# A four-layer hybrid block on one core: recurrence parted behind its scan, an up product ahead of the down products, other unread products at the beginning

## The chip, the cores and the metric

The kernel runs on one core of one Trainium2 chip. The metric is the device time of one execution in microseconds (us). Three executions of the kernel before took 451.08, 451.56 and 452.63 us; their median is 451.56. The core has TensorE (matrix products), VectorE, ScalarE and GpSimd (element by element), and SyncE, which only issues transfers. Each engine works through its own list of instructions in order; semaphores order the lists among each other.

## The reference, cut to what matters

The input x is 8 batches of 256 steps of 256 numbers. Four residual layers follow each other, each with a layer norm in front:

```python
x = x + recurrence(layernorm(x))   # 32 complex states per batch, h = A*h + B*x, y = Re(C*h) + D*x
x = x + ffn(layernorm(x))          # up, gate: 256 -> 1024 with ternary weights; silu(up)*gate; down: 1024 -> 256
x = x + attention(layernorm(x))    # 16 heads of 16, causal, softmax
x = x + ffn(layernorm(x))          # the same weights again
```

A ternary weight is sign(W) * (|W| > scale/2) times scale, where scale is the mean of |W| over the whole matrix. So no product of the feed-forward layer can start before the sum over a whole weight matrix is known.

## The kernel before, in words

**Tiling.** One batch is one unit of work: 256 steps are two tiles of 128 partitions. In the program the four layers have numbers: norm 0 is that of the recurrence, norm 1 and feed-forward 0 come next, norm 2 is that of attention, norm 3 and feed-forward 1 come last. `moments(m, q, src)` (L719) takes mean and variance on VectorE, GpSimd makes the reciprocal root with a power (`norm_rstd`, L375 to L383), `normalise` (L729) applies both on VectorE, `transpose_norm` on TensorE turns the result and ScalarE copies it out of the accumulators; for norms 1 and 3 `low` (L736) adds the float16 low part on VectorE.

**Feed-forward.** `up_gate` (L1127) makes 8 products k = 0 to 7 (even k up, odd k gate), each of 8 matmuls, in a ring of three accumulator banks `ffn_ps[k % 3]`. For a pair u = k // 2, ScalarE takes the tanh, VectorE makes the gated up (`up1`, L773) and the hidden tile (`hid`, L778), ScalarE rounds it to float16 (`hid_hi`), and GpSimd makes the low part (`hid_lo`, L398). `down` (L1150) multiplies both by the down weights; its first matmul waits for three of the four low parts and its seventh pair for the last. `ffn_residual` (L781) adds the result to x.

**Attention.** `scores` (L1180) makes logits only for the row maxima (`row_max`, L824), in four groups of heads; `logits_t` (L1216) makes them again, transposed; ScalarE takes the exponential, GpSimd masks the diagonal blocks (`mask`, L418 to L426), `weigh_v` multiplies by v. Queries and keys are cut in three bfloat16 parts (`part0`, `rest1`, `part1`, `part2`, L807 to L823), which transfers stack for the next batch. `normalise_heads` divides by the row sums, `project_out` and `residual3` end the layer.

**Recurrence.** VectorE turns the inputs by a phase, adds (L747 to L751), runs a scan along the steps (L753), and turns the states back with two products of 64 partitions, both of whose inputs lie in SBUF (L755, L756). `output_map` multiplies by C, and `residual1` (L758) adds the skip from GpSimd.

**The order of the work** is written out by hand for each engine. Two opening stages (`first_trip`, `second_trip`) are followed by seven trips, b = 1 to 7. A trip holds attention of batch b, the end of feed-forward 0 of batch b + 1, feed-forward 1 of batch b - 1 and the recurrence of batch b + 2, and begins the moments of norm 0 of batch b + 3. Trips 1 to 4 are alike. Trip 5 has no batch b + 3 (no `load`), trip 6 has no recurrence either (no `rec`), and trip 7 is a shorter one. On VectorE, the recurrence stands whole between `row_max(b, 2)` and `ffn_residual(0, b + 1)`. On TensorE, after `scores(b, 2)`, both `down(0, b + 1)` stand ahead of the first product of feed-forward 1.

**The beginning.** The weights' absolute sums are made on ScalarE (L586), summed over partitions by TensorE (`total`, L1275), and turned to a threshold by VectorE (`threshold`, L908). `stay_busy(n)` (L1260) issues n matmuls of 512 columns whose result nobody reads. `output_map(0)` stands ahead of `total(0)`.

Of the kernel before, what the change touches and what calls it, by code (L numbers as in the profile page):

```python
# [5 lines left out]
def hybrid_block_kernel(nc, x, nu, theta, b_maps, c_maps, dvec,  # L6
# [16 lines left out]
    P = 128  # L23
# [4 lines left out]
    NE = FE // P  # L28
# [22 lines left out]
    with ctx:  # L51
# [658 lines left out]
        def _(dve):  # L710
# [30 lines left out]

            def recurrence(q):

                dve.wait_ge(s_bu, q + 1)

                lo, hi = slice(0, 2 * NST), slice(2 * NST, P)
                v.scalar_tensor_tensor(rec[lo, 0], att_side[lo, 0:T], col[lo, 5:6], cos_t[lo, :], ALU.mult, ALU.mult)  # L747
                v.scalar_tensor_tensor(rec[lo, 1], att_side[hi, 0:T], col[lo, 12:13], sin_t[lo, :], ALU.mult,
                                       ALU.mult).then_inc(s_rot, 1)
                dve.wait_ge(s_rot, q * 2 + 1)  # L750
                v.tensor_tensor(rec[lo, 2], rec[lo, 0], rec[lo, 1], ALU.add).then_inc(s_rot, 1)  # L751
                dve.wait_ge(s_rot, q * 2 + 2)
                v.tensor_tensor_scan(rec[lo, 3], decay[lo, :], rec[lo, 2], 0.0, ALU.mult, ALU.add).then_inc(s_rec, 1)  # L753
                dve.wait_ge(s_rec, q * 2 + 1)
                v.tensor_tensor(rec_o[lo, :], rec[lo, 3], rot_out[lo, 0], ALU.mult)  # L755
                v.tensor_tensor(rec_o[hi, :], rec[lo, 3], rot_out[lo, 1], ALU.mult).then_inc(s_rec, 1)  # L756

            def residual1(q):  # L758
# [250 lines left out]
            def trip(b, rec=True, load=True):  # L1009
# [9 lines left out]
                if rec:  # L1019
                    recurrence(b + 2)  # L1020
                dve.wait_ge(s_xbo, b + 1)
                ffn_residual(0, b + 1, x1, x2)
                dve.wait_ge(s_res[0], b + 2)
                moments(2, b + 1, x2)
                normalise(2, b + 1, x2)
                row_max(b, 3)
                max_parts(b)
                if rec:
                    residual1(b + 2)
                hidden(1, b - 1, (0,))  # L1030
                if rec:
                    moments(1, b + 2, x1)
                hidden(1, b - 1, (1,))
                if rec:
# [7 lines left out]
                hidden(1, b - 1, (5,))  # L1042
                part1(b + 1)
                if load:
                    dve.wait_ge(s_x, b * 16 + 64)
                    moments(0, b + 3, xin)
                hidden(1, b - 1, (6,))
                part2(b + 1)
                hidden(1, b - 1, (7,))
                normalise_heads(b, 0)  # L1050
# [50 lines left out]
        def _(pe):  # L1101
# [157 lines left out]

            def stay_busy(n):  # L1260

                for _ in range(n):
                    t_.matmul(att_ps[:, 2, :].rearrange("p (h k) -> p h k", h=HG), ident_b[:, :],
                              ident_b[:, :].unsqueeze(1).to_broadcast([P, HG, P]), start=True, stop=True)
# [5 lines left out]
            input_maps(0)  # L1270
            stay_busy(8)

            def total(m):
                pe.wait_ge(s_abs, m + 1)
                t_.matmul(att_ps[:, m, 0:1], ones[:, :], wsum[:, m:m + 1], start=True, stop=True).then_inc(s_tot, 1)  # L1275

            output_map(0)
            total(0)
            stay_busy(9)
            total(1)  # L1280
            stay_busy(5)
            transpose_norm(1, 0)
            total(2)

            def first_trip():
# [54 lines left out]
            def trip(b, odd, rec=True):  # L1340
# [11 lines left out]
                scores(b, 2, odd)  # L1352
                pe.wait_ge(s_hi[3], b)
                pe.wait_ge(s_lo[3], b)
                down(0, b + 1, 0)
                down(0, b + 1, 1)
                up_gate(1, b - 1, (0,))
                scores(b, 3, odd)
# [113 lines left out]
```

## Time and profile before

The profiled execution took 452.1 us, of which 450.4 lie between its first and its last instruction (the span). Cut at the points where VectorE begins the moments of norm 3, it has these stages:

| stage | from, to (us) | length (us) |
|---|---|---|
| beginning, up to the first up product | 0 to 26.43 | 26.43 |
| first and second opening stage | 26.43 to 115.04 | 88.61 |
| trip 1 | 115.04 to 162.93 | 47.89 |
| trips 2, 3, 4 | 162.93 to 305.22 | 47.44, 47.43, 47.42 |
| trip 5 | 305.22 to 351.77 | 46.55 |
| trip 6 | 351.77 to 395.77 | 44.00 |
| trip 7 and the last feed-forward | 395.77 to 450.40 | 54.63 |

Over the span TensorE is busy 384.8 us (85%), VectorE 355.5 (79%), GpSimd 201.9 (45%) and ScalarE 178.3 (40%). The mean granted clock of TensorE is 0.973 of its full 2.4 GHz; it lies below in three places: from 15 to 22 us, around 77 to 84 and around 90 to 94. To read it: a busy share says nothing of who waits for whom in a trip. For that one follows a trip in the timelines, where the bracket behind an instruction tells how long its engine was idle before it and which instruction ended that.

### The profile page before, as it was taken

The page shows a single profiled execution, that of the slowest core. Times are in us where ns is not written, and L with a number is a line of the kernel's source. Part 1 is how long each engine was busy: PE and PEld are TensorE (multiplying, and loading weights), DVE is VectorE, ACT ScalarE, POOL GpSimd, SP SyncE. Part 2 cuts the span into 40 slices and gives each one's busy share as a digit, 9 for nine tenths or more (in the row PEclk, how much of TensorE's full clock was granted, in tenths as well). Part 3 has the DMA queues.
Part 4 walks back from the last instruction along what each step waited for, and adds up shares of the span by engine and source line. Part 5 has one row for each costly group of instructions (what it writes and reads, how often), then busy time and mean ns, then how long its engine had stood idle before and what let it go on. Part 6 is the DMA issues. An engine that isn't in the chain of part 4 may idle for free.

```text
span 450.4 us, 8742 instructions
## 1 busy us (share of the span) xinstructions
PE 384.8 (85%) x3182; PEld 288.8 (64%) x3182; DVE 355.5 (79%) x673; ACT 178.3 (40%) x295; POOL 201.9 (45%) x261
## 2 busy tenths in 40 slices
PE   6658875688999898989998999899999879877795
PEld 2346554465777687758775877577767667655473
DVE  7797688767888988898989897889888866885443
ACT  3853231054327431562238133823273226316322
POOL 5238226027415762294428551675064424523413
PEclk9699999789999999999999999999999999999899
DMA  6800092019002910091009300650047003600000
GB/s 195 295 1 1 25 127 38 1 36 119 14 0 47 100 48 0 14 125 52 0 2 110 53 23 2 84 62 18 1 63 82 25 1 57 87 25 3 1 25 23
DMA packets 23075, 22.39 MB, mean 50 GB/s; under 512 B 2947, under 2 KB 22531, under 8 KB 23043
## 3 DMA queue, kind: packets, MB, share of 16 engines
q1 hardware_dynamic: 23046, 21.99, 29.7%
q8 instruction: 19, 0.31, 0.3%
q14 instruction: 10, 0.08, 0.1%
HBM read 7.08 MB, written 2.10 MB: 20 GB/s over the span
## 4 chain that ended last, share of the span: by engine, by line
DVE 41%; PE 29%; issue 13%; POOL 9%; ACT 6%; DVEq 1%; DMA 1%; POOLq 0%; ACTq 0%; SPq 0%
PE ffn_side L1159 7%; PE ffn_ps L1145 6%; DVE nmax L828 5%; DVE stats L721 4%; DVE h L732 4%; DVE up L773 4%; PE att_side L1256 3%; DVE nmax L831 3%; ACT pexp L564 3%; POOL rstd L382 3%; PE att_ps L1176 3%; PE att_ps L1169 2%; DVE hid L778 2%; POOL pexp L425 2%; POOL hid_lo L398 2%
## 5 line engine op out<-in xcount | busy, mean ns | idle before, releaser
L398 POOL TENSOR_TENSOR hid_lo<-hid,hid_hi 128x512 f16<-128x512 f32 x64 | 75.0, 1176 | 60.3 <-ACT hid_hi L537 60.2
L532 ACT ACTIVATE th<-ffn_ps,k_tanh 128x512 f32<-128x512 f32 x64 | 44.2, 691 | 89.5 <-PE ffn_ps L1145 89.5
L1159 PE MATMUL ffn_side<-wd_q,hid_hi 128*128 128x256 f16 x256 | 59.6, 279 | 9.7 <-POOL hid_lo L398 9.7
L425 POOL TENSOR_SCALAR_AFFINE_SELECT pexp<-pexp 128x512 f32<-128x512 f32 x64 | 53.9, 869 | 30.3 <-ACT pexp L564 30.3
L379 POOL TENSOR_SCALAR vs<-mv 128x2 f32<-128x2 f32 x32 | 6.5, 202 | 128.5 <-DVE mv L726 128.1
L1159 PE MATMUL ffn_side<-wd_q,hid_lo 128*128 128x256 f16 x256 | 59.3, 278 | 0.0
L773 DVE SCALAR_TENSOR_TENSOR up<-th,ffn_ps 128x512 f32<-128x512 f32 x64 | 43.5, 679 | 19.0 <-ACT th L532 14.2
L537 ACT CAST hid_hi<-hid 128x512 f16<-128x512 f32 x64 | 40.0, 624 | 39.6 <-DVE hid L778 33.8
L564 ACT ACTIVATE pexp<-att_ps 128x1024 f32<-128x1024 f32 x64 | 48.9, 827 | 5.0 <-PE att_ps L1225 4.8
L778 DVE SCALAR_TENSOR_TENSOR hid<-up,ffn_ps 128x512 f32<-128x512 f32 x64 | 43.6, 682 | 5.7 <-PE ffn_ps L1145 3.3
L828 DVE TENSOR_REDUCE nmax<-att_ps 128x4 f32<-128x1024 f32 x32 | 38.8, 1212 | 2.2 <-PE att_ps L1193 2.1
L1159 PEld LDWEIGHTS ffn_side<-wd_q,hid_hi 128*128 128x128 f16 x256 | 25.6, 100 | 16.7 <-POOL hid_lo L398 6.7
L1145 PE MATMUL ffn_ps<-h1T_hi,wu_q 128*128 128x256 f16 x128 | 30.5, 278 | 6.4 <-DVE up L773 4.7
L732 DVE TENSOR_SCALAR h<-x,mv,rstd 128x256 f32<-128x256 f32 x48 | 23.5, 532 | 13.4 <-POOL rstd L382 13.4
L1145 PE MATMUL ffn_ps<-h1T_hi,wg_q 128*128 128x256 f16 x128 | 30.0, 275 | 1.2 <-DVE up L773 1.2
L1145 PE MATMUL ffn_ps<-h1T_lo,wu_q 128*128 128x256 f16 x128 | 30.4, 277 | 0.0
L1145 PE MATMUL ffn_ps<-h3T_hi,wu_q 128*128 128x256 f16 x128 | 29.7, 273 | 0.7 <-DVE h3T_lo L739 0.4
L1145 PE MATMUL ffn_ps<-h3T_hi,wg_q 128*128 128x256 f16 x128 | 29.7, 273 | 0.6 <-DVE up L773 0.6
L1145 PE MATMUL ffn_ps<-h1T_lo,wg_q 128*128 128x256 f16 x128 | 29.8, 274 | 0.0
L1145 PE MATMUL ffn_ps<-h3T_lo,wu_q 128*128 128x256 f16 x128 | 29.7, 272 | 0.0
L1145 PE MATMUL ffn_ps<-h3T_lo,wg_q 128*128 128x256 f16 x128 | 29.6, 272 | 0.0
L1159 PEld LDWEIGHTS ffn_side<-wd_q,hid_lo 128*128 128x128 f16 x256 | 25.6, 100 | 3.6 <-issue 0.3
(173 smaller groups left out, 856.5 us busy)
## 6 DMA issues: line engine op xcount, KB each, us to landing
w_f<-parts SPq DMA_DIRECT2D x48, 128.0 KB, 4.8
q_even<-parts SPq DMA_DIRECT2D x24, 128.0 KB, 4.2
k_even<-parts SPq DMA_DIRECT2D x24, 128.0 KB, 5.5
xin<-in_x SPq DMA_DIRECT2D x8, 256.0 KB, 2.7
out<-x SPq DMA_DIRECT2D x8, 256.0 KB, 2.2
w_f<-in_w_up SPq DMA_DIRECT2D x1, 1024.0 KB, 8.3
w_f<-in_w_gate SPq DMA_DIRECT2D x1, 1024.0 KB, 10.5
w_f<-in_w_down SPq DMA_DIRECT2D x1, 1024.0 KB, 13.0
```

Source lines behind the costliest of these rows:

```text
L398: g.tensor_tensor(hid_lo[:, 2 * u:2 * u + 2], hid[:, u % 2], hid_hi[:, 2 * u:2 * u + 2], ALU.subtract).then_inc(s_hlo[f], 1)
L425: g.affine_select(out=blocks, in_=blocks, compare_op=ALU.is_ge, fill=0.0, base=0, pattern=[[0, HG], [1, P]], channel_multiplier=-1).then_i ...
L532: a.activation(th[:, u % 2], ffn_ps[2 * u % 3][:, :], ACT.Tanh, scale=k_tanh[:, 0:1]).then_inc(s_th[f], 1)
L537: a.copy(hid_hi[:, 2 * u:2 * u + 2], hid[:, u % 2]).then_inc(s_hhi[f], 1)
L564: a.activation(pexp[:, k % 2, c0:c1], src, ACT.Exp).then_inc(s_exp, 1)
L721: ins = v.bn_stats(stats[:, m, t], src[:, t])
L732: ins = v.tensor_scalar(h[m][:, t], src[:, t], mv[:, m, t, 0:1], rstd[:, m, t:t + 1], ALU.subtract, ALU.mult)
L773: v.scalar_tensor_tensor(up1[:, u % 2], th[:, u % 2], 1.0, ffn_ps[k % 3][:, :], ALU.add, ALU.mult).then_inc(s_up1[f], 1)
L778: v.scalar_tensor_tensor(hid[:, u % 2], up1[:, u % 2], KHID, ffn_ps[k % 3][:, :], ALU.mult, ALU.mult).then_inc(s_hid[f], 1)
L828: v.tensor_reduce(nmax[:, 1, hs], att_ps[:, 0:2, :].rearrange("p a (h k) -> p (a h) k", k=T), AX.X, ALU.max, negate=True).then_inc(s_max, 1)
L1145: ins = t_.matmul(ffn_ps[k % 3][:, e % 2], (wu_q, wg_q)[j][:, c, e * P:(e + 1) * P], src[:, c], start=(c == 0 and part == 0), stop=(c == K ...
L1159: ins = t_.matmul(ffn_side[:, t * D:(t + 1) * D], src[:, e, t * P:(t + 1) * P], wd_q[:, e], start=(e == 0 and part == 0), stop=(e == NE - ...
```

## The change

On VectorE, the recurrence is cut in two functions: `states` (phase, sum, scan) and `rotate_back` (the two products behind the scan). In the trips, `rotate_back` now stands behind the moments of norm 2 instead of ahead of the residual. The moments of norm 1 stand directly behind `residual1`, ahead of the hidden tiles 0 and 1 of feed-forward 1. The last hidden tiles 6 and 7 and `part2` are drawn together, and the moments of norm 0 come behind them. On TensorE, the first up product of feed-forward 1 goes ahead of the two down products; its waits for the copies of norm 3 are those inside `up_gate`, and it waits for the gated up that frees its bank. In the beginning, the numbers of unread products change, `total(0)` goes ahead of `output_map(0)`, and six unread products into `ffn_ps[2]` are put in front of the first up product. In the opening stages `recurrence` still calls both halves.

```diff
--- before.py
+++ after.py
@@ -739,7 +739,7 @@
                 v.tensor_tensor(hT_lo[m][:, :, :], side[m][:, :].rearrange("p (k t) -> p k t", k=KD),
                                 hT_hi[m][:, :, :], ALU.subtract).then_inc(s_lo[m], 1)
 
-            def recurrence(q):
+            def states(q):
 
                 dve.wait_ge(s_bu, q + 1)
 
@@ -751,9 +751,16 @@
                 v.tensor_tensor(rec[lo, 2], rec[lo, 0], rec[lo, 1], ALU.add).then_inc(s_rot, 1)
                 dve.wait_ge(s_rot, q * 2 + 2)
                 v.tensor_tensor_scan(rec[lo, 3], decay[lo, :], rec[lo, 2], 0.0, ALU.mult, ALU.add).then_inc(s_rec, 1)
+
+            def rotate_back(q):
+                lo, hi = slice(0, 2 * NST), slice(2 * NST, P)
                 dve.wait_ge(s_rec, q * 2 + 1)
                 v.tensor_tensor(rec_o[lo, :], rec[lo, 3], rot_out[lo, 0], ALU.mult)
                 v.tensor_tensor(rec_o[hi, :], rec[lo, 3], rot_out[lo, 1], ALU.mult).then_inc(s_rec, 1)
+
+            def recurrence(q):
+                states(q)
+                rotate_back(q)
 
             def residual1(q):
                 dve.wait_ge(s_xd, q * TT + TT)
@@ -1017,20 +1024,20 @@
                 hidden(0, b + 1, (6, 7))
                 row_max(b, 2)
                 if rec:
-                    recurrence(b + 2)
+                    states(b + 2)
                 dve.wait_ge(s_xbo, b + 1)
                 ffn_residual(0, b + 1, x1, x2)
                 dve.wait_ge(s_res[0], b + 2)
                 moments(2, b + 1, x2)
+                if rec:
+                    rotate_back(b + 2)
                 normalise(2, b + 1, x2)
                 row_max(b, 3)
                 max_parts(b)
                 if rec:
                     residual1(b + 2)
-                hidden(1, b - 1, (0,))
-                if rec:
                     moments(1, b + 2, x1)
-                hidden(1, b - 1, (1,))
+                hidden(1, b - 1, (0, 1))
                 if rec:
                     normalise(1, b + 2, x1)
                 hidden(1, b - 1, (2, 3))
@@ -1041,12 +1048,11 @@
                 rest1(b + 1)
                 hidden(1, b - 1, (5,))
                 part1(b + 1)
+                hidden(1, b - 1, (6, 7))
+                part2(b + 1)
                 if load:
                     dve.wait_ge(s_x, b * 16 + 64)
                     moments(0, b + 3, xin)
-                hidden(1, b - 1, (6,))
-                part2(b + 1)
-                hidden(1, b - 1, (7,))
                 normalise_heads(b, 0)
                 normalise_heads(b, 1)
                 if rec:
@@ -1257,10 +1263,11 @@
                                         start=(c == 0), stop=(c == KD - 1))
                 ins.then_inc(s_wo, 1)
 
-            def stay_busy(n):
+            def stay_busy(n, bank=None):
 
                 for _ in range(n):
-                    t_.matmul(att_ps[:, 2, :].rearrange("p (h k) -> p h k", h=HG), ident_b[:, :],
+                    out = att_ps[:, 2, :] if bank is None else bank[:, :, :].rearrange("p a t -> p (a t)")
+                    t_.matmul(out.rearrange("p (h k) -> p h k", h=HG), ident_b[:, :],
                               ident_b[:, :].unsqueeze(1).to_broadcast([P, HG, P]), start=True, stop=True)
 
             pe.wait_ge(s_const, 2)
@@ -1268,19 +1275,21 @@
             transpose_norm(0, 0)
             pe.wait_ge(s_maps, 16 * len(maps))
             input_maps(0)
-            stay_busy(8)
+            stay_busy(11)
 
             def total(m):
                 pe.wait_ge(s_abs, m + 1)
                 t_.matmul(att_ps[:, m, 0:1], ones[:, :], wsum[:, m:m + 1], start=True, stop=True).then_inc(s_tot, 1)
 
+            total(0)
+            stay_busy(5)
             output_map(0)
-            total(0)
-            stay_busy(9)
+            stay_busy(8)
             total(1)
-            stay_busy(5)
+            stay_busy(12)
             transpose_norm(1, 0)
             total(2)
+            stay_busy(6, ffn_ps[2])
 
             def first_trip():
                 up_gate(0, 0, range(0, 4), fresh=True)
@@ -1350,11 +1359,10 @@
                 if rec:
                     input_maps(b + 2)
                 scores(b, 2, odd)
-                pe.wait_ge(s_hi[3], b)
-                pe.wait_ge(s_lo[3], b)
+                pe.wait_ge(s_up1[0], b * (NE // 2) + 2 * (NE // 2))
+                up_gate(1, b - 1, (0,))
                 down(0, b + 1, 0)
                 down(0, b + 1, 1)
-                up_gate(1, b - 1, (0,))
                 scores(b, 3, odd)
                 up_gate(1, b - 1, (1, 2))
                 transpose_norm(2, b + 1)
```

## Rows read from the trace of the kernel before

**Rows 1.** Busy time by stage: us, each engine's busy us (instructions), clock, DMA; one trip.

```profile
210.37:257.80 47.43, 44.26 (x392) 34.63 (x391) 41.80 (x80) 20.01 (x34) 24.18 (x30) 1.00 0.32 45
```

**Rows 2.** Timeline of TensorE, same trip: start, duration, operation, [idle before, what ended it].

```profile
220.67 0.28 PE L1159 MATMUL ffn_side<-wd_q,hid_hi 128*128 128x256 f16 x1 [0.43 <-POOL hid_lo L398]
...
222.75 0.27 PE L1159 MATMUL ffn_side<-wd_q,hid_lo 128*128 128x256 f16 x1
...
227.27 0.66 PE L1108 MATMUL ffn_side<-ident,h 128*128 128x128 f32 x4 [0.52 <-DVE h L732]
...
234.34 0.27 PE L1145 MATMUL ffn_ps<-h3T_lo,wu_q 128*128 128x256 f16 x1
...
235.17 0.63 PE L1108 MATMUL ffn_side<-ident,h 128*128 128x128 f32 x4 [0.56 <-DVE h L732]
...
244.68 0.28 PE L1145 MATMUL ffn_ps<-h1T_hi,wu_q 128*128 128x256 f16 x1 [1.11 <-DVE up L773]
```

**Rows 3.** Timeline of VectorE, same trip.

```profile
222.55 0.42 DVE L755 TENSOR_TENSOR rec_o<-rec,rot_out 64x256 f32<-64x256 f32 x1
...
223.43 0.75 DVE L783 SCALAR_TENSOR_TENSOR x<-ffn_side,k_down,x 128x512 f32<-128x512 f32 x1
...
226.48 0.74 DVE L732 TENSOR_SCALAR h<-x,mv,rstd 128x256 f32<-128x256 f32 x2 [1.16 <-POOL rstd L382]
...
242.79 0.74 DVE L721 BATCH_NORM_STATS2 stats<-xin 128x6 f32<-128x256 f32 x2
...
243.94 0.69 DVE L773 SCALAR_TENSOR_TENSOR up<-th,ffn_ps 128x512 f32<-128x512 f32 x1
...
244.54 1.22 DVE L822 TENSOR_TENSOR parts<-qk_r,parts 128x1024 bf16<-128x1024 f32 x1
```

**Rows 4.** Timeline of GpSimd, same trip.

```profile
225.75 0.69 POOL L382 TENSOR_TENSOR rstd<-vs,expo 128x2 f32<-128x2 f32 x1
...
244.54 2.30 POOL L425 TENSOR_SCALAR_AFFINE_SELECT pexp<-pexp 128x512 f32<-128x512 f32 x2 [0.59 <-ACT pexp L564]
```

**Rows 5.** Timeline in trip 6: last down product and the residual add behind it.

```profile
365.48 0.27 PE L1159 MATMUL ffn_side<-wd_q,hid_lo 128*128 128x256 f16 x1
...
365.87 0.75 DVE L783 SCALAR_TENSOR_TENSOR x<-ffn_side,k_down,x 128x512 f32<-128x512 f32 x1 [2.68 <-PE ffn_side L1159]
```

**Rows 6.** Timeline of the beginning, all engines.

```profile
10.81 1.89 PE L1263 MATMUL att_ps<-ident_b 128*128 128x512 bf16 x8
...
14.10 0.19 ACT L586 ACTIVATION_READ_ACCUMULATOR absw<-w_f 128x1 f32 x1
...
16.16 2.08 PE L1123 MATMUL att_side<-c_w,rec_o 128*128 128x256 f32 x4 [3.46 <-DVE rec_o L756]
...
16.18 1.41 POOL L394 TENSOR_TENSOR xd<-xd,xin 128x256 f32<-128x256 f32 x2 [5.64 <-DVE rec_o L756]
...
18.49 0.16 DVE L911 TENSOR_SCALAR wscale<-att_ps 128x1 f32<-128x1 f32 x1 [2.39 <-PE att_ps L1275]
...
19.60 0.68 DVE L761 TENSOR_TENSOR x<-att_side,xd 128x512 f32<-128x512 f32 x1
...
22.19 1.08 POOL L382 TENSOR_TENSOR rstd<-vs,expo 128x2 f32<-128x2 f32 x1
...
24.10 0.66 PE L1108 MATMUL ffn_side<-ident,h 128*128 128x128 f32 x4 [0.60 <-DVE h L732]
```

**Rows 7.** Timeline of VectorE and GpSimd in trip 5: third part, last masks.

```profile
338.11 1.64 DVE L822 TENSOR_TENSOR parts<-qk_r,parts 128x1024 bf16<-128x1024 f32 x1
...
339.26 1.57 POOL L425 TENSOR_SCALAR_AFFINE_SELECT pexp<-pexp 128x512 f32<-128x512 f32 x2 [0.59 <-ACT pexp L564]
```

**Rows 8.** Timeline of TensorE in the second opening stage: two pauses.

```profile
64.01 0.63 PE L1108 MATMUL att_side<-ident,h 128*128 128x128 f32 x4 [2.61 <-DVE h L732]
...
76.68 0.38 PE L1189 MATMUL att_ps<-causal,ident_b 128*128 128x256 bf16 x1 [2.93 <-DVE nmax L828]
```

**Rows 9.** Busy time by stage, rest of the second opening stage.

```profile
75.40:115.04 39.64, 30.33 (x224) 21.21 (x225) 27.42 (x53) 11.51 (x19) 13.51 (x20) 0.87 0.41 55
```

## Prediction

> **What bounds the kernel now.** I read the busy table by stage first, cut where the third residual add ends a trip, then the timelines of VectorE, TensorE and GpSimd in one trip, then the beginning. Trips 1 to 4 are alike; in the one shown TensorE is busy 44.26 of 47.43 us and VectorE 41.80 [rows 1]. First, second and third norm are norms 0, 1 and 2 of the program. No engine is the bound alone: the trip is a ring of hand-overs, and what counts is which wait lies on it. The reader should follow it so. VectorE makes the last hidden tile, GpSimd its low part; for that TensorE stops a second time in the down products (0.43 us before 220.67) and issues the last at 222.75 [rows 2]. VectorE adds the residual at 223.43 and has the third norm's moments 1.16 us before 226.48; in those 1.16 us it waits for GpSimd's power [rows 3, 4]. TensorE waits for that norm until 227.27, then issues without a stop to 234.34, and waits again for the second norm until 235.17 [rows 2]. From there logits, exponentials and masks follow each other; the last two masks end at 244.54 + 2.30 = 246.84 [rows 4]. What follows on TensorE (last value products, v, down, output projection) has no stop and ends the trip. One more stop, 1.11 us before 244.68, waits for a gated up that VectorE makes at 243.94 [rows 2, 3], but the masks end later, so this stop alone ends nothing.
>
> **The change, term by term.** All sums are made against the profiled execution: its span is 450.4 us, with 1.7 us around it 452.1, which is 0.54 above the median 451.56.
>
> *Up product ahead of the down products (trips 1 to 6).* Matmuls of this shape are 0.109 us apart (20 down products from 220.67 to 222.75, both ends counted) [rows 2]; 8 of them are 0.87 us. They now lie in front of the down products, where TensorE would stop for low parts. The last stop, 220.67, is set by GpSimd, so the last down product still goes at 222.75; the 0.87 us behind it disappear. But they bring TensorE only sooner to the norm at 227.27, for which it waits already. Direct gain 0; if the inserted product overran the stop, it would cost at most 0.87 - 0.43 = 0.44.
>
> *Recurrence parted.* The two products that rotate back take 223.43 - 222.55 = 0.88 us [rows 3] and stand ahead of the residual add, for which the down products are long issued. From the last down product to this add, where VectorE really waits for it, 365.87 - 365.48 = 0.39 us pass [rows 5]; the add can start at 222.75 + 0.39 = 223.14, not at 222.55. So 0.29 of the 0.88 are won; what is late next is the down product. The moments then end at 226.48 - 1.16 - 0.29 = 225.03, and the two products run until 225.91, in the very time in which GpSimd does variance and power. If these do not disturb each other, the norm starts 1.16 later, at 226.19, 0.29 earlier than now. But they do, I think: a power that takes 0.69 us in the trip [rows 4] took 1.08 at 22.19, beside VectorE's quantising products, which read two SBUF tensors [rows 6]; and two masks take 2.30 us beside the third bfloat16 part (1.22 us, also two SBUF tensors) [rows 3, 4], 1.57 where half of that part is past [rows 7]. I let the power start when the second product ends: 225.91 + 0.69 + 0.04 = 226.64, 0.16 later than now. If the variance too waits until both products are through, the whole 1.16 begins there: 227.07, 0.59 later. So: between -0.29 and +0.59, taken +0.16, nearest to the 22.19 row, where the variance slipped through and the power waited.
> The Trainium skill ("SBUF — State Buffer", "Who interferes with whom") says that a VectorE instruction with two SBUF inputs and a GpSimd instruction that reads SBUF exclude each other for a whole instruction, the first comer winning. By that rule the norm starts 0.16 to 0.59 later, against this change; the rows above agree in kind, and their sizes are used here.
>
> *What this does to TensorE.* From 227.27 to 234.34 + 0.11 = 234.45 it has no stop [rows 2], so with the norm 0.16 late it is free at 234.61.
>
> *Second norm's moments beside their residual.* The moments move ahead of one gated up (0.60 us from one such operation to the next, 243.94 to 244.54 [rows 3]), so GpSimd's power for this norm comes about 0.6 earlier, and the wait for it is filled by up and hidden tile. TensorE's wait before 235.17 is then no longer for the norm: it transposes at 234.61, 0.56 sooner. The next lateness is TensorE's own queue. The up that moved behind the moments is wanted by TensorE's third gate product a good 0.2 us after it is made by this reckoning; if it slips, that costs up to 0.3. Bounds of this gain: 235.17 - 234.45 + 0.29 = 1.01 (no interference) and 0.13 (norm at 227.07). Exponentials and masks hang on these logits and move by the same amount.
>
> *Parts and masks.* The first norm's moments leave the place between the second bfloat16 part and the gated up, so this up starts at 242.79 instead of 243.94; the 1.11 us stop on TensorE goes. The third part follows an up (0.60) and a hidden tile (taken as 0.8, with its wait for that up): start 242.79 + 1.40 = 244.19, end 245.41, where it ended at 244.54 + 1.22 = 245.76 [rows 3]. The two masks end 246.84 - 245.76 = 1.08 after it, so 0.35 sooner. Nothing if masks and part do not exclude each other. The moments now end about 246.4, just before the masks free GpSimd for that norm's power; no cost.
> Trips 1 to 4: 0.56 + 0.35 = 0.91 each, 3.64 together (bounds 4 x 0.13 = 0.5 and 4 x 1.36 = 5.4). Trip 5 has no such moments; there the third part only moves behind one hidden tile: it starts at 338.11 + 0.8, runs 1.22, ends at 340.13 instead of 339.75, and the masks with it 0.38 later [rows 7]. Trip 5: 0.56 - 0.38 = +0.18. Trip 6 has the same order without a recurrence: -0.38.
>
> *Beginning.* Today the first weight's total stands behind the output map: VectorE waits 2.39 us for it, until 18.49, though the sum was there at 14.29 [rows 6]. The total goes ahead; VectorE goes on at 16.10, and after 19.60 - 18.49 = 1.11 us of its own stands before the first residual at 17.21. What is late next: the skip on GpSimd, 16.18 + 1.41 = 17.59 [rows 6]; and if its second add takes turns with the quantising product (half of 1.22, so 0.61 as an estimate), 18.2. With 0.06 to the add: residual at 17.65 to 18.26 instead of 19.60, gain 1.95 to 1.34, the latter taken, as two inputs meet again. The added unread products are 0.236 us each at full clock (1.89 / 8): 11 of them end at 13.4, then a pause of 1 us to the total, 5 more to about 16. A pause of 2.61 us did not bring the clock down [rows 8], so TensorE enters the output map at full clock; the 2.08 us at 16.16 were at half [rows 6]. Map (half of 2.08), 8, a total (about 0.4) and 12 end at 16.16 + 1.04 + 1.89 + 0.4 + 2.83 = 22.3, before the second norm's transposes (24.10 - 1.34 = 22.76). The 6 later ones fill a wait. The first trips wait for nothing fixed in time, so the gain is kept.
>
> Sum: 3.64 + 0.18 - 0.38 + 1.34 = 4.78. 452.1 - 4.78 = 447.3 for an execution like the profiled one; from the median, **446.8 us**.
>
> **Rivals.**
> 1. *No interference* at the power and in the beginning: trips 1.01 + 0.35 = 1.36 each, 5.4; trip 5 +0.6, trip 6 -0.38, beginning 1.95: 7.6, so 444.0. For it: the two products use half the partitions and are short. Against: the 22.19 row.
> 2. *Full exclusion*, variance and power both behind the products: 0.13 + 0.35 = 0.48 each, 1.9; trip 5 -0.25, trip 6 -0.38, beginning 1.34: 2.6, so 449.0. For it: VectorE issues the second product right behind the first. It is also what the rule of the Trainium skill above ("SBUF — State Buffer", "Who interferes with whom") gives at its strictest.
> 3. *The beginning does not pay*: TensorE is cold there in spite of the 16 products, each takes up to twice 0.236, the 5 delay the map to about 17, and 20 more in front of the transposes (some still cold) end near 24.7, 0.6 later than now: 4.78 - 1.34 - 0.6 = 2.8, so 448.7.
> 4. *The trips do not pay*: another hand-over in the ring takes the norm's place (the up behind the moments, or the masks); only the beginning is left: 450.2.
> 5. *Slower: TensorE's clock falls in the trips.* Its wait ahead of the third norm grows to 0.52 + 0.87 + 0.16 = 1.55 us. A pause of 2.93 us, before 76.68, was followed by half clock; one of 2.61, before 64.01, was not [rows 8]. [...] Price: from 75.40 to 115.04 the mean clock is 0.87, 10.3 us at half clock in two stretches [rows 9], so 2.6 us of work lost in each; in five trips 13, less the gain: about 460.
>
> **How the numbers follow.** Forecast 0.43 (its own range 445.4 to 448.2); rival 1 0.19; rival 2 0.15; rival 3 0.08; rival 4 0.10; rival 5 0.05. The forecast is the likeliest. The range reaches down to rival 1 with a little below and up past rivals 2 and 3 to rival 4: 443.7 to 450.2. A measurement tells 0.3%, 1.35 us, from no change: faster means below 450.2, slower above 452.9. The forecast and rivals 1 to 3 are faster (0.85). Rival 4 lies at the border: 0.03 of its 0.10 faster, 0.06 the same, 0.01 slower. Rival 5 is slower (0.05). That makes 0.88, 0.06 and 0.06.
>
> **What would show it.** Right: the rotating products stand between moments and third norm, and GpSimd's power beside them is longer than 0.69; the residual add starts 0.4 after the last down product; TensorE's stop for the second norm (0.56) and the one of 1.11 are gone, and its wait for the third norm is near 1.5; trips 1 to 4 take 46.5, trip 5 about 46.4 and trip 6 44.4; VectorE's first residual lies near 18.3. Wrong: TensorE waits for a gated up in the middle of the trip, the clock row shows half speed inside trips, or the stretch up to the first up product is not shorter than its 26.43 us.

## The result, and the profile after

The changed kernel takes 447.61 us (median of 6 runs, 446.72 to 449.25), the kernel before beside it 451.93 (6 runs, 451.08 to 452.70). The ratio is 0.9908, with a 95% interval of 0.9891 to 0.9925: about 1% faster. The profiled execution took 447.76 us, with a span of 446.0; before it was 450.4. Cut at the same points, the two spans compare so:

| stage | before (us) | after (us) | measured | forecast |
|---|---|---|---|---|
| up to the first up product | 26.45 | 25.09 | -1.36 | -1.34 |
| both opening stages | 88.59 | 88.53 | -0.06 | 0 |
| trip 1 | 47.89 | 47.23 | -0.66 | -0.91 |
| trips 2, 3, 4 | 47.44, 47.43, 47.42 | 46.22, 46.28, 46.21 | -3.58 | -2.73 |
| trip 5 | 46.55 | 46.10 | -0.45 | -0.18 |
| trip 6 | 44.00 | 45.94 | +1.94 | +0.38 |
| trip 7 and the last feed-forward | 54.63 | 54.40 | -0.23 | 0 |
| sum | 450.4 | 446.0 | -4.4 | -4.78 |

The first up product itself starts at 26.45 in the kernel before; at 26.43, where the table of stages cuts, its weights begin to load.

The sum agrees better than its terms. Read first, as before, the busy time by stage: trip 2, trip 5, trip 6, and three single microseconds of trip 6.

```profile
160.85:207.07 46.22, 44.01 (x392) 34.69 (x391) 40.65 (x79) 19.89 (x34) 24.16 (x30) 1.00 0.29 47
299.56:345.66 46.10, 43.98 (x393) 34.65 (x391) 39.09 (x74) 19.84 (x34) 20.52 (x24) 1.00 0.28 42
345.66:391.60 45.94, 39.64 (x338) 29.23 (x335) 32.32 (x56) 17.09 (x29) 18.33 (x21) 0.96 0.26 41
365.00:366.00 1.00, 0.96 (x3) 0.88 (x4) 0.86 (x5) 0.48 (x1) 0.00 (x0) 0.69 0.00 0
366.00:367.00 1.00, 1.00 (x4) 0.72 (x4) 0.90 (x3) 0.00 (x0) 0.00 (x0) 0.50 0.00 0
367.00:368.00 1.00, 1.00 (x4) 0.63 (x2) 1.00 (x2) 0.00 (x0) 0.00 (x0) 0.50 0.00 0
```

The full trips are shorter although TensorE is busy nearly as long as before (44.01 us in trip 2, 44.26 in [rows 1]): what went is waiting. Of the six trips, trip 6 alone is longer, and it alone has a mean clock below 1.00; three of its microseconds are at 0.50 to 0.69, and 0.50 is the 1.2 GHz level.

In trip 3, which now starts at 207.07, VectorE shows the parted recurrence and the two norms. These lines answer to [rows 3]:

```profile
219.83 0.75 DVE L790 SCALAR_TENSOR_TENSOR x<-ffn_side,k_down,x 128x512 f32<-128x512 f32 x1 [0.62 <-PE ffn_side L1165]
...
221.64 0.38 DVE L758 TENSOR_TENSOR rec_o<-rec,rot_out 64x256 f32<-64x256 f32 x1
222.04 0.42 DVE L759 TENSOR_TENSOR rec_o<-rec,rot_out 64x256 f32<-64x256 f32 x1
223.04 0.73 DVE L732 TENSOR_SCALAR h<-x,mv,rstd 128x256 f32<-128x256 f32 x2 [0.59 <-POOL rstd L382]
...
226.31 0.68 DVE L768 TENSOR_TENSOR x<-att_side,xd 128x512 f32<-128x512 f32 x1
...
229.46 0.73 DVE L732 TENSOR_SCALAR h<-x,mv,rstd 128x256 f32<-128x256 f32 x2
```

GpSimd in the same trip (for [rows 4]): the power beside the two products, the next norm's power, the last masks.

```profile
221.89 0.19 POOL L379 TENSOR_SCALAR vs<-mv 128x2 f32<-128x2 f32 x1 [4.57 <-DVE mv L726]
222.16 0.85 POOL L382 TENSOR_TENSOR rstd<-vs,expo 128x2 f32<-128x2 f32 x1
...
228.57 0.69 POOL L382 TENSOR_TENSOR rstd<-vs,expo 128x2 f32<-128x2 f32 x1
...
240.35 2.04 POOL L425 TENSOR_SCALAR_AFFINE_SELECT pexp<-pexp 128x512 f32<-128x512 f32 x2 [0.59 <-ACT pexp L564]
```

And TensorE (for [rows 2]): the stops of 0.56 and 1.11 are gone, the one ahead of the third norm has grown from 0.52 to 1.26, and one for the masks is new.

```profile
223.84 0.66 PE L1114 MATMUL ffn_side<-ident,h 128*128 128x128 f32 x4 [1.26 <-DVE h L732]
...
241.86 0.64 PE L1249 MATMUL att_side<-pexp,v_s 128*32 128x256 f32 x8 [0.69 <-POOL pexp L425]
```

Counted from the trip's start, the residual add went from 13.06 to 12.76, the third norm from 16.11 to 15.97, and the end of the last masks from 244.54 + 2.30 - 210.37 = 36.47 to 35.32, 1.15 sooner. The trip is shorter by the same 1.15 (47.43 to 46.28).

### The profile page after: what moved, and what is told of

Same layout as the page of the kernel before. It is cut to its first block, busy times and chain, and to the rows that moved or that the text cites. A ratio compares the mean times of both kernels' runs of the same rounds, so it can differ in the third digit from the quotient of the medians.

```text
span 446.0 us, 8779 instructions
## 1 busy us (share of the span) xinstructions
PE 386.3 (87%) x3202; PEld 290.1 (65%) x3202; DVE 349.7 (78%) x673; ACT 177.5 (40%) x295; POOL 203.0 (46%) x261
## 4 chain that ended last, share of the span: by engine, by line
PE 49%; DVE 22%; POOL 14%; ACT 7%; issue 6%; DMA 1%; POOLq 1%; SPq 0%; DVEq 0%; ACTq 0%
PE ffn_ps L1151 11%; PE ffn_side L1165 11%; PE att_ps L1175 7%; POOL pexp L425 6%; ACT pexp L564 4%; PE att_side L1262 4%; POOL hid_lo L398 3%; PE att_ps L1182 3%; DVE stats L721 3%; DVE h L732 2%; DVE nmax L835 2%; PE ffn_side L1114 2%; POOL rstd L382 2%; PE att_side L1249 2%; PE att_ps L1199 2%
## 5 line engine op out<-in xcount | busy, mean ns | idle before, releaser
L1249 PE MATMUL att_side<-pexp,v_s 128*32 128x256 f32 x256 | 20.4, 391 | 7.0 <-POOL pexp L425 6.2
```

The costliest lines, as they stand in the source:

```text
L1249: t_.matmul(att_side[32 * hh:32 * hh + 32, c0:c0 + T], v_s[:, 0, head(g, hh)], pexp[:, g % 2, hh * T:(hh + 1) * T], start=True, stop=False ...
```

## The experiments

**One part of the change at a time.** The theory was that of the forecast, except that what had been seen in the changed kernel's trace was by then known. The four were run once each, with the profiler; the kernel before beside them took 453.63. A whole time of one execution also holds stretches at half clock elsewhere, which differ from one execution to the next, so the parts are compared by the lengths of trips.

*The up product alone.*

```diff
-                pe.wait_ge(s_hi[3], b)
-                pe.wait_ge(s_lo[3], b)
+                pe.wait_ge(s_up1[0], b * (NE // 2) + 2 * (NE // 2))
+                up_gate(1, b - 1, (0,))
                 down(0, b + 1, 0)
                 down(0, b + 1, 1)
-                up_gate(1, b - 1, (0,))
```

> The kernel before with one part of the change: the up product ahead of the down products (trips 1 to 6). My theory: the 0.87 us of products only lie where TensorE stops for low parts, and in trips 1 to 5 the third norm ends the next wait anyway, so these stay at 47.4 us (trip 5 at 46.55) within 0.1. In trip 6 the part alone lengthens the wait ahead of the third norm from 0.24 to about 1.1 us, and TensorE's clock falls to half there, as it does in the changed kernel: trip 6 about 45.5 us instead of 44.00. Rival: trip 6 grew by the masks that wait for the third bfloat16 part; then trip 6 stays at 44.0 here, with the clock at 1.00.

Measured: 453.49 us; trips 1 to 6 take 47.91, 47.46, 47.45, 47.45, 46.59 and 44.02, as before. The up gives nothing by itself. Trip 6 kept full clock, so what had been expected there did not come in this execution, although the stops of 1.12 and 0.77 us stood there.

*The recurrence parted alone.*

```diff
...
-                    recurrence(b + 2)
+                    states(b + 2)
...
                 moments(2, b + 1, x2)
+                if rec:
+                    rotate_back(b + 2)
                 normalise(2, b + 1, x2)
```

> The kernel before with one part: the two rotating products behind the third norm's moments. In the changed kernel that norm begins 0.14 us earlier in the trip than before (15.97 instead of 16.11), with GpSimd's power at 0.85 us. My theory: TensorE is without a stop from that norm to the second norm's transposes, but these wait for the second norm by VectorE, which also comes 0.14 earlier: trips 1 to 4 shorter by 0.1 to 0.2 us each, trip 5 too, trip 6 unchanged. The forecast's step (norm 0.16 later) would lengthen each by 0.16. Without any interference each would be shorter by 0.3.

Measured: 449.35 us; trips 1 to 5 take 47.77, 47.33, 47.22, 47.33 and 46.44, 0.1 to 0.2 less than before. GpSimd's power is 0.85 beside the products, and the third norm is 15.98 us after the start of trip 3, as in the changed kernel.

*The first residual and the second norm's moments together.*

```diff
                     residual1(b + 2)
-                hidden(1, b - 1, (0,))
-                if rec:
                     moments(1, b + 2, x1)
-                hidden(1, b - 1, (1,))
+                hidden(1, b - 1, (0, 1))
```

> The kernel before with one part: the second norm's moments directly behind their residual. My theory: the second norm comes early enough that TensorE's own queue ends the wait before its transposes, 235.17 - 234.45 = 0.72 us sooner in a trip; logits, exponentials and masks follow, so trips 1 to 5 shorter by about 0.7 each, trip 6 unchanged (it has no second norm). Rival: the gated up that is now behind the moments is late for TensorE's third gate product; then TensorE has a new stop in front of it and the trips gain less than 0.4.

Measured: 448.77 us; trips 1 to 5 take 47.16, 46.86, 46.71, 46.62 and 45.88, so 0.58 to 0.80 less; trip 6 stays at 44.02. TensorE no longer stops for the second norm. This is the largest part of the gain in the trips.

*The parts and the first norm's moments.*

```diff
                 part1(b + 1)
+                hidden(1, b - 1, (6, 7))
+                part2(b + 1)
                 if load:
                     dve.wait_ge(s_x, b * 16 + 64)
                     moments(0, b + 3, xin)
-                hidden(1, b - 1, (6,))
-                part2(b + 1)
-                hidden(1, b - 1, (7,))
```

> The kernel before with one part: the last two hidden tiles together, the third bfloat16 part behind them, the first norm's moments behind that. My theory: masks and third part exclude each other, so the last two masks end where the third part lets them: trips 1 to 4 shorter by about 0.3 us each, trip 5 and trip 6 longer by about 0.38 each (there the part only moves back). Rival: the trip is freed by the gated up that comes 1.15 us earlier (TensorE's stop of 1.11 us); then trips 1 to 4 shorter by about 1.1 each and trips 5 and 6 unchanged.

Measured: 451.34 us; trips 1 to 6 take 47.79, 47.17, 47.18, 47.17, 46.93 and 44.36: 0.10 less in trip 1, 0.25 less in trips 2 to 4, 0.38 and 0.36 more in trips 5 and 6. Over trips 1 to 4 the parts nearly add up: +0.09 for the up, -0.53, -2.83 and -0.87 for the others, together -4.14, where the whole change has -4.24. Trip by trip they do so only in trip 3 (-1.16 against -1.15) and nearly in trip 4 (-1.11 against -1.21); trip 1 gains less with the whole change than with the parts (-0.66 against -0.93), trip 2 more (-1.22 against -0.94), and why is not shown.

**Trip 6 and the beginning, timed several times.** The kernel before beside these four took 452.88 us (median of 13).

*The changed kernel again, with no edit.*

> The changed kernel once more, as the base of this comparison. In its first profile TensorE's clock fell in trip 6 (0.96 over the trip) and the trip took 45.94 us instead of 44.00; in the run with the up product alone the same two pauses stood there (1.12 and 0.77 us with four transposes between them), the clock stayed at 1.00 and the trip took 44.02. My theory: whether it falls there is decided anew in each execution, by something that the program does not set; so trip 6 is either near 45.9 with a clock of 0.96 or near 44.4 (44.00 and 0.38 for the masks) with 1.00. Rival: it is the changed order of the masks and parts; then trip 6 is 45.9 again whatever the clock. Ratio to the kernel before 0.989 to 0.992.

Measured: the changed kernel takes 448.34 us, ratio 0.9909 (0.9893 to 0.9925); trip 6 takes 45.97 with a mean clock of 0.96.

*Five unread products in front of the third norm's transposes in trip 6.*

```diff
...
                 up_gate(1, b - 1, (1, 2))
+                if not rec:
+                    stay_busy(5, spare=att_side)
                 transpose_norm(2, b + 1)
```

> The changed kernel with five unread products (0.236 us each) in trip 6 ahead of the third norm's transposes, into an accumulator bank that is free there. My theory: they fill the 1.12 us pause, so that the clock never falls there: trip 6 at 44.4 with a clock of 1.00 in every execution; the median 0 to 1.5 us below the changed kernel, by how often the clock falls there. Rival (masks and parts): trip 6 stays near 45.9.

Measured: 446.74 us, ratio 0.9876 (0.9858 to 0.9893). TensorE around the third norm of trip 6 in the changed kernel:

```profile
363.61 0.66 PE L1114 MATMUL ffn_side<-ident,h 128*128 128x128 f32 x4 [1.12 <-DVE h L732]
365.04 3.41 PE L1175 MATMUL att_ps<-h2T,wq_s 128*128 128x256 f32 x8 [0.77 <-ACT h2T L526]
```

The same place with the five products, which leave no stop ahead of the transposes:

```profile
363.31 1.24 PE L1271 MATMUL att_side<-ident_b 128*128 128x512 bf16 x5
364.60 0.66 PE L1114 MATMUL ffn_side<-ident,h 128*128 128x128 f32 x4
366.02 1.97 PE L1175 MATMUL att_ps<-h2T,wq_s 128*128 128x256 f32 x8 [0.77 <-ACT h2T L526]
```

The eight projections take 1.97 us instead of 3.41, and trip 6 is 44.37 long, which is 44.00 + 0.37 for the masks. The medians of this kernel and of the changed one differ by 1.60 us, as 45.97 and 44.37 do. That they agree to 0.01 is luck, since single executions of each kernel spread by 1.4 to 2.1 us.

*The same, and for trips without a load the old order of tiles and third part.*

```diff
-                hidden(1, b - 1, (6, 7))
-                part2(b + 1)
                 if load:
+                    hidden(1, b - 1, (6, 7))
+                    part2(b + 1)
...
+                else:
+                    hidden(1, b - 1, (6,))
+                    part2(b + 1)
+                    hidden(1, b - 1, (7,))
...
```

> The changed kernel with the five unread products in trip 6 and, in trips 5 and 6, where no first norm's moments are left, the old order of hidden tile, third part, hidden tile. My theory: the masks end 0.38 us sooner in each of these trips: trip 5 at 45.7 instead of 46.10, trip 6 at 44.0; median 0.7 us below the kernel with the filler alone. Rival: the last hidden tile is what TensorE waits for there; then no gain.

Measured: 446.74 us, ratio 0.9872 (0.9855 to 0.9888). Trips 5 and 6 are 45.73 and 44.00 long, as expected, but trip 7 and the last feed-forward had a mean clock of 0.92 and 0.94 in the profiled execution (0.95 and 0.98 in that of the kernel with the five products alone), and the time can't be told from that of the kernel with the five products.

*The beginning alone: its part of the change, made in the kernel before.*

```diff
...
-            stay_busy(8)
+            stay_busy(11)
...
+            total(0)
+            stay_busy(5)
             output_map(0)
-            total(0)
-            stay_busy(9)
+            stay_busy(8)
             total(1)
-            stay_busy(5)
+            stay_busy(12)
             transpose_norm(1, 0)
             total(2)
+            stay_busy(6, ffn_ps[2])
```

> The kernel before with the beginning of the change. The kernel before reaches its first up product at 26.45 us where the clock fell ahead of the output map (this fell in four of its six profiled relatives), and at 25.4 where it did not; the changed one at 25.09. My theory: the unread products keep the clock, and the total in front takes VectorE's 2.39 us wait, of which GpSimd's skip gives back about 1: first up product at 25.1 in every execution, that is 1.3 us gained where the clock fell and 0.3 where not; median 0.5 to 1.3 us below the kernel before (ratio about 0.998), trips as before. The forecast was 1.34 always.

Measured: 450.71 us, ratio 0.9962 (0.9946 to 0.9978); first up product at 24.98, trips as before. The gain in time, 0.38% or about 1.7 us, is more than the 0.5 to 1.3 expected; the beginning accounts for 26.45 - 24.98 = 1.47 at most, and what gave the rest is not shown. One count in that expectation was wrong: of the five profiled kernels with the old beginning, three (before, the up alone, the moments alone) fell to half clock around the output map and had their first up product at 26.27 to 26.45; two (recurrence parted, parts) stayed at full and had it at 25.40 and 25.46.

**What remained: the up's part in trip 6, the power, and which edit pays in the beginning.** The kernel before beside these took 452.14 (median of 11).

*The up product behind the down products again, all else as changed.*

```diff
-                pe.wait_ge(s_up1[0], b * (NE // 2) + 2 * (NE // 2))
-                up_gate(1, b - 1, (0,))
+                pe.wait_ge(s_hi[3], b)
+                pe.wait_ge(s_lo[3], b)
                 down(0, b + 1, 0)
                 down(0, b + 1, 1)
+                up_gate(1, b - 1, (0,))
```

> The changed kernel, but with the up product behind the two down products again, in all trips. Theory: by itself the up moves nothing that ends a trip, and in trip 6 it only makes the wait for the third norm long enough for the clock to fall. Then trips 2 to 4 stay at 46.2 to 46.3 us, trip 5 at 46.1, trip 6 is 44.00 + 0.38 = 44.4 at a granted clock of 1.00 instead of 45.95 at 0.96, and the time is 1.6 us below the changed kernel (447.6 to 448.3): ratio to before near 0.988. Rival: the 0.87 us of the up are part of what the trips gain, so that trips 2 to 4 come to 46.5 to 47.1 us and the ratio to 0.991 or above. Second rival: trip 6 falls to half clock here too, because the parts or masks and not the up do it; then trip 6 stays near 45.9.

Measured: 447.04 us (444.66 to 449.38), ratio 0.9896 (0.9872 to 0.9921), an interval that holds both 0.988 and 0.991. The stages tell more than the time: trips 2 to 5 take 46.23, 46.29, 46.22 and 46.11, like those of the changed kernel to 0.01 us, so the up is worth nothing in them. Trip 6 takes 44.37 at full clock in the one profiled execution.

*That, with the old order of tiles and third part in trips 5 and 6 as well.*

```diff
-                hidden(1, b - 1, (6, 7))
-                part2(b + 1)
                 if load:
+                    hidden(1, b - 1, (6, 7))
+                    part2(b + 1)
...
+                else:
+                    hidden(1, b - 1, (6,))
+                    part2(b + 1)
+                    hidden(1, b - 1, (7,))
...
```

> As the run with the up product behind the down products, and besides, in the trips without a load (5 and 6), the old order of hidden tile 6, third part, hidden tile 7. Theory: trip 5 is 45.7 and trip 6 is 44.0 us, each 0.38 shorter, the rest unchanged; the ratio to before is 0.986 to 0.987, about 0.75 us below the run beside it. Rival: the masks of trips 5 and 6 don't end those trips, so that both stay at 46.1 and 44.4 and the time with them.

Measured: 447.53 us (445.51 to 449.43), ratio 0.9884 (0.9855 to 0.9913). Trip 5 is 45.73 as expected, trip 6 is 45.14 and not 44.0. The last long stop of TensorE ahead of that:

```profile
356.40 0.27 PE L1169 MATMUL ffn_side<-wd_q,hid_hi 128*128 128x256 f16 x1 [1.89 <-POOL hid_lo L398]
```

And the busy time from there, in single microseconds (the clock is the fourth number from the end):

```profile
356.00:357.00 1.00, 0.59 (x6) 0.57 (x7) 1.00 (x2) 0.60 (x1) 0.26 (x1) 1.00 0.00 0
357.00:358.00 1.00, 1.00 (x9) 0.70 (x6) 1.00 (x2) 0.01 (x1) 0.91 (x1) 0.62 0.00 0
358.00:359.00 1.00, 1.00 (x6) 0.52 (x5) 0.10 (x1) 0.00 (x0) 0.24 (x1) 0.50 0.00 0
```

Here the clock falls behind the stop of 1.89 us in the down products, where the up is not in question. The kernel without the mend has the same stop (1.88 us) in trip 6 and no fall.

*The rotating products behind the third norm.*

```diff
                 moments(2, b + 1, x2)
+                normalise(2, b + 1, x2)
                 if rec:
                     rotate_back(b + 2)
-                normalise(2, b + 1, x2)
```

> The changed kernel, but with the two products that rotate back behind the third norm instead of ahead of it. Theory: they lengthen GpSimd's power from 0.69 to 0.85 us by sharing reads and do nothing else to it; with the products gone from beside it the power is 0.69 again and the norm of trip 3 comes 15.8 us after the trip's start instead of 15.97, the second norm still in time, so that the trip is 46.1 to 46.2. Rival (exclusion, the products take whole turns): the norm comes 0.4 us sooner or more. Second rival: the later rotation makes the first residual and with it the second norm late, and trips 2 to 4 come to 46.4 to 47.

Measured: 450.97 us. The power is back at 0.69 and the norm at 15.82 us, as the theory had it, but trips 2 to 4 are 46.9 to 47.0 long, as the second rival had it. VectorE in trip 3:

```profile
223.75 0.74 DVE L732 TENSOR_SCALAR h<-x,mv,rstd 128x256 f32<-128x256 f32 x2 [1.16 <-POOL rstd L382]
224.41 0.41 DVE L758 TENSOR_TENSOR rec_o<-rec,rot_out 64x256 f32<-64x256 f32 x1
...
227.91 0.68 DVE L768 TENSOR_TENSOR x<-att_side,xd 128x512 f32<-128x512 f32 x1
```

TensorE, behind the map and the queries:

```profile
228.83 0.27 PE L1218 MATMUL att_side<-ident_b,nmax_p 128*48 128x128 bf16 x2 [0.28 <-DVE x L768]
```

The first residual comes 19.98 us after the trip's start instead of 19.24; TensorE, which writes the bank `att_side` that this residual reads, waits for it. The 0.28 is only the last part of it; in all, the second norm's transposes come 0.74 later in the trip. The 0.74 is the whole loss of trip 3 (47.02 against 46.28).

*Nothing but the first total ahead of the output map, in the kernel before.*

```diff
-            output_map(0)
             total(0)
+            output_map(0)
             stay_busy(9)
```

> The kernel before, with nothing changed but the first weight's total ahead of the output map; the unread products are 8, 9 and 5 as before. Theory: the place of the total releases VectorE, whose first residual moves from 19.60 us to 18.2 to 18.3; the first up product is at 25.1 to 25.4 us where the clock is at full before the map, and about 25.9 to 26.3 where it is at half, because then map, totals and 14 unread products run at half rate. Rival: the added unread products are what brings the first up product forward; then it stays at 26.3 to 26.5 with the clock at half and 25.4 with it at full, as in the kernels that leave the beginning alone. Trips unchanged at 47.4.

Measured: 450.58 us; the first residual is at 18.10 and the first up product at 24.96, though the clock is at half from 17 to 20 us:

```profile
17.00:20.00 3.00, 3.00 (x9) 1.07 (x8) 2.24 (x7) 3.00 (x4) 1.06 (x1) 0.50 1.04 318
```

The kernels with the whole new beginning have this product at 24.85 to 25.09. So the place of the total gives the whole gain, and the added unread products have no part in it. The expectation that half clock would leave 25.9 to 26.3 was wrong here: VectorE gets the total at 16.15, ahead of the map's end, and the residual waits for the skip. But the clock fell only within the map, which took 1.38 us. A map at half clock from its start (2.08 us) would end at 16.17 + 2.08 = 18.25, so the residual would come about 0.2 later; this is an estimate, which no run shows.

## Why the prediction was right, and where its terms were not

*The up, "direct gain 0".* Right, shown from both sides: alone it moves no trip by more than 0.04 us, taken away again it moves none of trips 1 to 5.

*The residual add, 0.29 sooner.* Right: 0.30, and it starts 0.37 after the last down product (0.39 in [rows 5]).

*The third norm, "taken +0.16".* This step failed in size and sign: the norm is 0.14 sooner. The failing words are "I let the power start when the second product ends". The power starts at 222.16, in the middle of that product, and is only 0.16 longer (0.85 against 0.69); without the products beside it, it is 0.69 again. The variance is not delayed visibly (0.19). The Trainium skill ("SBUF — State Buffer", "Who interferes with whom") calls the port pair that two such instructions share an exclusive lock. The trace agrees in kind and not in size: a power that waited from 222.16 for the end of the product, 222.46, would be 0.30 longer, and it is 0.16. Rivals 1 and 2 fall with this: their norms were to be 0.29 sooner and 0.59 later.

*The second norm.* Right in mechanism. The stop ahead of 235.17 was worth 0.72 with the norm on time, and the moments alone gave 0.72 in trip 3. With the third norm 0.14 sooner, not 0.16 later, the two make 0.86 instead of 0.56.

*The masks, 0.35.* Mis-sized: 0.25 in the run with the parts alone. There the third part ends 0.25 sooner and the last masks keep their distance to its end (1.08 us in trips 3 and 5, in both kernels). In trip 1 it is only 0.10. There the kernel before is not released by the masks, which end 36.73 us after the trip's start: TensorE, late by its stop of 1.36 for the gated up, issues the last value products only at 37.01. With the parts alone the masks end at 36.83, and TensorE follows them at 36.88.

*Trip 5.* Its 0.38 for the masks was right (46.93 against 46.55 with the parts alone); the norms err as in the other trips: forecast -0.18, measured -0.45.

*Trip 6, +0.38.* The term itself was right (+0.37 for the masks, with the five products); what was missing is the clock, 1.57 us more. Rival 5 had named the mechanism and the wrong place: it expected the fall in five full trips, and set a pause of 2.93 us that was followed by half clock against one of 2.61 that was not. In the full trips the stop is 1.26 and the clock stays at 1.00. In trip 6 stops of 1.12 and 0.77 us, with only 0.66 us of transposes between, were followed by half clock in three of four profiled executions with this order (both of the changed kernel, and the one with the rotation behind the norm, 46.01; not the one with the up alone). With five unread products in place of the first stop the clock stayed at full in both. In the eight executions without the up ahead, the stops of trip 6 were followed by a fall once, at another place. So the fall is more frequent behind these stops, and the length of one stop does not decide it; these are few executions. The up is thus not free: it is what turns TensorE's stop of 0.24 there into one of 1.12. The Trainium skill ("TensorE: Matmul & The Clock Gate", "What's actually happening") says that the chip's watch over activity runs on without regard to when a kernel starts; by that, equal stops may fall or not, as here, but no run shows the watch itself.

*The beginning, -1.34.* The number came out and half of its reason did not. That the skip would be longer beside the quantising product was right in kind: 1.86 instead of 1.41 us, so 0.45 more where 0.61 was put. The residual came at 18.23 (forecast up to 18.26) because this execution also had its recurrence 0.15 later. That TensorE must enter the map at full clock and keep it was not needed. In all fourteen traces the first up product follows the first residual by 6.85 to 6.87 us, so only what holds up that residual counts here. And the 1.34 holds against a beginning at half clock alone; against one at full clock (25.40 and 25.46) the new beginnings (24.85 to 25.09) gain 0.3 to 0.6. That the forecast hit is luck in so far as the profiled execution of the kernel before was one with half clock there.

The errors cancel: trips 1 to 5 gave 0.87 more than forecast, trip 6 took 1.56 back. That the sum is good is luck; that VectorE's order, and not the up, shortens the trips was foreseen.

## What to carry to other kernels

A step that only fills a wait gains nothing, and it can cost something elsewhere: look at what the engine does in the wait that grows instead, above all in shorter stages that lack the other work. Take each edit's worth in one stage's length, not in the kernel's time: 0.1 us per trip is plain in the stages and lost among executions that spread by 1 to 5 us. Two stages in which the same edit has opposite signs (the parts, with and without a load) deserve two orders.

## What the runs showed that was not expected

The same stop can be followed by half clock or not. In the kernel before, 3.46 us ahead of the output map were, and the map took 2.08 us [rows 6]. With the recurrence parted alone, where the beginning is the same, TensorE has at this place:

```profile
16.15 1.13 PE L1132 MATMUL att_side<-c_w,rec_o 128*128 128x256 f32 x4 [3.50 <-DVE rec_o L759]
```

The map is not at half clock there. A second such place stands in the second opening stage, ahead of the transposes of a norm. The changed kernel's stop there was not followed by a fall (TensorE's row, and the busy time from there):

```profile
62.63 0.63 PE L1114 MATMUL att_side<-ident,h 128*128 128x128 f32 x4 [2.61 <-DVE h L732]
62.63:65.63 3.00, 3.00 (x27) 2.64 (x28) 2.29 (x4) 2.30 (x4) 1.82 (x3) 1.00 1.16 119
```

With the five products in trip 6, which change nothing up to there, it was:

```profile
62.50 1.09 PE L1114 MATMUL att_side<-ident,h 128*128 128x128 f32 x4 [2.62 <-DVE h L732]
62.50:65.50 3.00, 3.00 (x14) 2.33 (x15) 1.73 (x3) 1.37 (x3) 1.82 (x3) 0.50 1.16 116
```

All fourteen profiled executions have this stop, of 2.61 or 2.62 us. In six it came with half clock, and their opening stages took 88.94 to 90.07 us; in the other eight it did not, and theirs took 88.01 to 88.64. So the two pauses that rival 5 compares [rows 8] bound nothing: the shorter one, too, can be followed by half clock. The kernel before has more such stretches than the three named with its profile: it is at half clock from 32.4 to 35.8 and from 424.9 to 428.3 us too.

Which of the two an execution gets is worth 1.0 us in the beginning (26.45 against 25.40) and 1.6 in trip 6; the kernel with the up behind the down products ran from 444.66 to 449.38, and of these executions only the first was traced. The fastest medians are those of the two versions with five unread products in trip 6, both 446.74, where the changed kernel beside them took 448.34.
